# A graph-attention and slice-mixer kernel: the tail after the adjacency stream reordered, twelve turned items moved, rows of a block dealt in runs

**Profile.** How to read it: one execution, slowest core, us unless ns; L and a number is a source line. 1 busy time by engine, 2 the same in 40 slices (tenths; PEclk the granted TensorE clock), 3 DMA queues, 4 the chain that set the end, 5 groups by cost and what they waited for, 6 DMA issues and landing times.

```text
span 962.2 us, 18549 instructions
## 1 busy us (share of the span) xinstructions
PE 905.0 (94%) x5953; PEld 704.8 (73%) x5953; DVE 703.2 (73%) x1441; ACT 696.0 (72%) x1156; POOL 205.6 (21%) x152
## 2 busy tenths in 40 slices
PE   6769999999999999999999999999999997789998
PEld 6647677777777777767677767677777775568998
DVE  5989466878787868696969696968787877536334
ACT  4358698878788888888888888887879796543320
POOL 0063001222131313131313040404031324200000
PEclk9869999999999999999999999999999999879999
DMA  6858999999999999999999999999999974176844
GB/s 198 353 206 339 409 403 408 375 401 386 404 387 405 388 401 386 404 385 409 380 408 383 410 382 410 381 409 384 406 385 404 388 246 154 45 246 204 252 121 110
DMA packets 128840, 326.04 MB, mean 339 GB/s; under 512 B 7816, under 2 KB 46088, under 8 KB 128800
## 3 DMA queue, kind: packets, MB, share of 16 engines
q1 hardware_dynamic: 103984, 301.41, 82.0%
q10 hardware_dynamic: 24816, 24.12, 7.2%
HBM read 301.39 MB, written 24.12 MB: 338 GB/s over the span
## 4 chain that ended last, share of the span: by engine, by line
PE 69%; DVE 19%; issue 6%; ACT 3%; DMA 2%; POOL 1%; ACTq 0%; DVEq 0%; SPq 0%; POOLq 0%
PE acc L1071 38%; PE pair L1071 12%; PE tp L1154 9%; PE pST L1071 5%; DVE mask L1530 4%; DVE r L1765 3%; PE tp L1215 2%; DVE lg L1767 2%; ACT adjT L938 2%; DVE r L1774 2%; PE tp L1444 1%; DVE vst L1489 1%; DMA swl<-slice_weights_scratch 1%; DVE xst L1483 1%; DMA xs<-in_x_dram 1%
## 5 line engine op out<-in xcount | busy, mean ns | idle before, releaser
L938 ACT ACTIVATE adjT<-tp 128x1024 fp32r<-128x1024 uint8 x512 | 493.4, 1034 | 79.9 <-PE acc L1071 51.2
L1071 PE MATMUL acc<-adjT,ghi 128*128 128x512 f32 x1024 | 432.1, 422 | 14.5 <-ACT adjT L938 10.5
L1071 PE MATMUL acc<-adjT,glo 128*128 128x512 f32 x1024 | 402.5, 393 | 0.0
L1530 DVE TENSOR_SCALAR mask<-adj 128x2048 uint8<-128x2048 int32 x256 | 337.1, 1327 | 57.1 <-PE tp L1154 55.2
L1071 PEld LDWEIGHTS acc<-adjT,ghi 128*128 128x128 f32 x1024 | 193.3, 189 | 65.0 <-ACT adjT L938 23.0
L1071 PEld LDWEIGHTS acc<-adjT,glo 128*128 128x128 f32 x1024 | 193.8, 189 | 35.8 <-issue 3.6
L1154 PEld LDWEIGHTS tp<-identb,mask 128*128 128x128 bf16 x2048 | 117.4, 98 | 74.7 <-issue 62.2
L1154 PE MATMUL tp<-identb,mask 128*128 128x128 bf16 x2048 | 159.7, 221 | 2.1 <-DVE flag L1620 2.1
L711 POOL TENSOR_TENSOR sw<-es,r 128x1024 f32<-128x1024 f32 x29 | 76.5, 2640 | 170.4 <-DVE r L1776 170.4
L683 POOL TENSOR_TENSOR c<-c,expo 128x8 f32<-128x8 f32 x16 | 26.3, 1641 | 268.8 <-ACT c L856 268.8
L1765 DVE TENSOR_REDUCE r<-pair 128x16 f32<-128x1024 f32 x29 | 35.4, 1220 | 50.7 <-PE pair L1071 50.7
(11 more groups left out here) (349 smaller groups left out, 988.7 us busy)
## 6 DMA issues: line engine op xcount, KB each, us to landing
adj<-in_adj_dram SPq DMA_DIRECT2D x128, 2048.0 KB, 11.3
slice_weights_scratch<-sw ACTq DMA_DIRECT2D x15, 1024.0 KB, 12.3
swl<-slice_weights_scratch SPq DMA_DIRECT2D x11, 1024.0 KB, 5.9
xs<-in_x_dram SPq DMA_DIRECT2D x16, 256.0 KB, 6.5
xin<-in_x_dram ACTq DMA_DIRECT2D x16, 256.0 KB, 14.7
x_scratch<-x ACTq DMA_DIRECT2D x16, 256.0 KB, 10.1
inT<-slice_weights_scratch SPq DMA_DIRECT2D x4, 1024.0 KB, 8.3
out_dram<-lg SPq DMA_DIRECT2D x16, 256.0 KB, 2.4
```

What stands on the lines that cost most here:

```text
L938: act.activation(adjT[:, n % NAT, :], tp8[m % NTP][:, n % GPM, :], ACT.Copy, bias=-FLOOR)\
L1071: return pe.matmul(out_ap, lhsT, rhs, start=start, stop=stop)
L1530: ts(mask[:, h % NMB, :, :], adjb[q % NBUF].rearrange("p (a h j) -> p a h j", a=TA, h=MPQ)[:, :, h % MPQ, :], 0, FLOOR, ALU.is_gt, ALU.add ...
```

**Old kernel.**

| | before |
|---|---|
| median of 3 runs | 963.5 us (962.43 to 964.52) |
| the profiled execution | 963.93 us, span 962.2 us |
| PE busy, whole span | 905.0 us (94%) |
| 300 to 600 us (stream) | PE busy 295.99 us, 396 GB/s |
| 798 to 858 us (tail) | PE busy 45.72 us of 60, granted clock 0.83, 154 GB/s |
| 858 to 888 us (mixer) | PE busy 27.70 us of 30, granted clock 1.00 |
| 888 to 962 us (final pass) | PE busy 70.60 us of 74, granted clock 1.00 |

**Computes.**

```python
# x: (8192, 128) f32, adj: (8192, 8192) int32
# stage 1: x1 = x + gnn(layernorm(x), adj)
h = h_in @ W_att                          # h_in from layernorm(x), row by row
e = h @ a_att[:F_] + (h @ a_att[F_:]).T
att = softmax(where(adj > 0, e, MASK_FILL), axis=1)
h_prime = att @ h
out = expmap0(sigmoid(logmap0(proj(elu(h_prime)))))    # row by row
# stage 2: x2 = x1 + ffn(layernorm(x1))
sw = softmax((xm @ W_slice.T + b_slice) / temp)        # (rows, 8 heads, 64 slices)
st = einsum('bhnc,bhng->bhgc', fx, sw) / (sw.sum(2) + 1e-5)   # sums over ALL rows
ot = hydra(st)                                         # the "mixer", 64 slices long
out = einsum('bhgc,bhng->bhnc', ot, sw) @ out_w.T + out_b     # rows again
```

**Modification.** Three things are done together. (1) The tail's queues are reordered on all four engines. Block e's means go to two banks in two halves (`last_means`), and its exponentials, elu, layer norm, transposes (`half_bank`) and both copies of them are done by halves, each with its own semaphore (`s_ag2`, `s_rd2`, `s_ex2`, `s_y2`, `s_xn2`, `s_xT2`, `s_xH2`, `s_xL2`). On GpSimd `prepare_mixer` is split: the bias part runs ahead of the first roots, the masks between the roots, and block d's weights behind both roots and block e's deviation. (2) Four blocks of slice weights are staged ahead instead of seven: the tail turns 23 items instead of 35, the mixer 16 as before, and the final pass 11 blocks instead of 8, through the same eight slots. (3) A partition holds four neighbouring rows (row 4p+a of a block) instead of rows 128 apart, in the views of x, the adjacency, x1, the slice weights and the output.

```diff
@@ -82,9 +82,10 @@
 (A_AE, A_DT, A_BL, A_BT, A_XL, A_XT, A_SEG, A_Z) = range(1, 9)
 NFB = 4
 NFW = 15
-NPRE = 7
-NREST = 8
-TAIL_ITEMS = 35
+NPRE = 4
+NREST = 11
+NSLOT = 8
+TAIL_ITEMS = 23
...
         block = ctx.enter_context(nc.Block())
-        x_v = x.rearrange("(s a p) d -> s p a d", a=TA, p=P)
+        x_v = x.rearrange("(s p a) d -> s p a d", a=TA, p=P)
         xp_v = x.rearrange("(s c p t) d -> s p c t d", c=TA // 2, p=P, t=2)
-        adj_v = adj.rearrange("(s a p) (q j) -> s q p a j", a=TA, p=P, j=STEP)
-        x1_v = x1_d.rearrange("(s a p) d -> s p a d", a=TA, p=P)
-        sw_v = sw_d.rearrange("(s a p) g -> s p a g", a=TA, p=P)
-        out_v = out.rearrange("(s a p) d -> s p a d", a=TA, p=P)
+        adj_v = adj.rearrange("(s p a) (q j) -> s q p a j", a=TA, p=P, j=STEP)
+        x1_v = x1_d.rearrange("(s p a) d -> s p a d", a=TA, p=P)
+        sw_v = sw_d.rearrange("(s p a) g -> s p a g", a=TA, p=P)
+        out_v = out.rearrange("(s p a) d -> s p a d", a=TA, p=P)
         def wait(eng, s, v):
...
@@ -517,8 +527,11 @@
         def logit_banks(e, a):
-            late = isinstance(e, int) and (e == NSB - 2 or e == NSB - 1 and a == 1)
+            late = isinstance(e, int) and e >= NSB - 2 and a == 0
             return late_pair if late else pair[:, :]
+
+        half_bank = lambda h: (acc, pL)[h][:, 0:PAIR * P]
+        last_means = lambda h: (pW, acc)[h][:, 0:PAIR * P].rearrange("p (a d) -> p a d", a=PAIR)
...
@@ -623,10 +636,9 @@
             sp.wait_ge(s_st, NSB + 1)
             for j in range(NFB):
                 load_x1(j)
-            sp.wait_ge(s_ft, WEIGHT_ITEMS + TA * (NPRE - 1))
-            load_rest(1)
-            sp.wait_ge(s_ft, WEIGHT_ITEMS + TA * NPRE)
-            load_rest(0)
+            for i in (NPRE - 2, NPRE - 1):
+                sp.wait_ge(s_ft, WEIGHT_ITEMS + TA * (i + 1))
+                load_rest(i % 2)
...
@@ -782,14 +802,14 @@
                 d, e = NSB - 2, NSB - 1
                 deviation(d)
                 keep_factor(d)
+                prepare_bias()
                 norm_roots(e)
                 pool.memset(x1n_late[:, :, 0], 1.0).then_inc(s_x1c, 1)
-                prepare_mixer()
+                prepare_masks()
                 sigmoid_roots(e)
-                slice_weights(d, 0)
                 deviation(e)
                 keep_factor(e)
-                pool.wait_ge(s_x1n, NSB)
+                slice_weights(d, 0)
                 slice_weights(d, 1)
                 slice_weights(e, 0)
...
@@ -977,25 +997,41 @@
                 copy_acc(e, False)
                 store_x1(d)
                 load_x(e)
+                act.wait_ge(s_x1, e)
+                for h in range(2):
+                    act.wait_ge(s_rd2, h + 1)
+                    for i in range(PAIR):
+                        a = PAIR * h + i
+                        last = act.activation(ex[:, a, 1:D], last_means(h)[:, i, 1:D], ACT.Exp,
+                                              scale=c4[:, R_RS, a:a + 1])
+                    last.then_inc(s_ex2, 1)
                 copy_x1nH(d)
-                exp_means(e)
-                copies(2)
-                square_elu(e)
-                exp_logits(d, 0)
+                for h in range(2):
+                    act.wait_ge(*((s_y, NSB) if h else (s_y2, 1)))
+                    for a in range(PAIR * h, PAIR * h + PAIR):
+                        last = act.activation(ex[:, a, :], yy[:, a, :], ACT.Square, accum_out=c4[:, R_Q, a:a + 1])
+                last.then_inc(s_sy, 1)
+                act.wait_ge(s_sy, NSB)
+                act.activation(c4[:, R_Q1, :], c4[:, R_Q, :], ACT.Copy, bias=1.0).then_inc(s_q1, 1)
                 copies(6)
                 sigmoid(e)
+                exp_logits(d, 0)
                 copies(1)
+                exp_norm(e)
                 exp_logits(d, 1)
-                exp_norm(e)
-                copies(9)
+                copies(3)
                 store_x1(e)
-                copy_x1nH(e)
-                copies(7)
-                store_sw(d)
+                copies(2)
+                act.wait_ge(s_xT2, 1)
+                act.activation(x1nH[:, 0:PAIR * P], half_bank(0), ACT.Copy).then_inc(s_xH2, 1)
+                act.wait_ge(s_x1T, NSB)
+                act.activation(x1nH[:, PAIR * P:ROWS], half_bank(1), ACT.Copy).then_inc(s_x1Tc, 1)
+                copies(3)
                 exp_logits(e, 0)
                 copies(2)
                 exp_logits(e, 1)
-                copies(TAIL_ITEMS - 27)
+                store_sw(d)
+                copies(TAIL_ITEMS - 17)
             with act.Else():
                 act.wait_ge(s_is, 1)
...
@@ -1062,7 +1098,7 @@
             for r in range(NREST):
                 for a in range(TA):
                     act.wait_ge(s_fT, TA * r + a + 1)
-                    act.activation(slots[r][:, a, :], tpf[a], ACT.Copy).then_inc(s_fTc, 1)
+                    act.activation(slots[r % NSLOT][:, a, :], tpf[a], ACT.Copy).then_inc(s_fTc, 1)
         @block.tensor
...
@@ -1186,9 +1222,16 @@
                 last.then_inc(s_x1T, 1)
             def logits(e, a, sums):
-                pe.wait_ge(s_x1L, e + 1)
+                if isinstance(e, int) and e == NSB - 1 and a == 0:
+                    pe.wait_ge(s_xL2, 1)
+                else:
+                    pe.wait_ge(s_x1L, e + 1)
                 pe.wait_ge(s_y, sums)
-                if not (isinstance(e, int) and e == NSB - 1):
+                if isinstance(e, int) and e == NSB - 2:
+                    pe.wait_ge(s_lm, PAIR * e)
+                elif isinstance(e, int) and e == NSB - 1:
+                    pe.wait_ge(s_lm, PAIR * e - PAIR + a + 1)
+                else:
                     wait(pe, s_lm, PAIR * e + a)
                 banks = logit_banks(e, a)
...
@@ -1287,24 +1330,41 @@
                     for _ in range(k):
                         turn(next(turned_next))
-                aggregate(e)
+                pe.wait_ge(s_accS, NSB)
+                pe.wait_ge(s_y, NSB - 1)
+                for h in range(2):
+                    for i in range(PAIR):
+                        a = PAIR * h + i
+                        last = mm(last_means(h)[:, i, :], accS[:, a * P:(a + 1) * P], WAe[:, :])
+                    last.then_inc(s_ag2, 1)
                 turn_x1n(d)
                 turns(2)
                 logits(d, 0, e)
                 turns(2)
-                logits(d, 1, e)
-                turns(11)
+                logits(d, 1, NSB)
+                turns(10)
+                pe.wait_ge(s_x1c, 3)
+                for h in range(2):
+                    pe.wait_ge(*((s_x1n, NSB) if h else (s_xn2, 1)))
+                    pe.wait_ge(*((s_lm, PAIR * e) if h else (s_y, NSB)))
+                    for i in range(PAIR):
+                        last = pe.transpose(half_bank(h)[:, i * P:(i + 1) * P], x1n_late[:, PAIR * h + i, :],
+                                            identf[:, :])
+                    last.then_inc((s_xT2, s_x1T)[h], 1)
+                logits(e, 0, NSB)
+                logits(e, 1, NSB)
+                turns(1)
                 slices(d, 0)
                 slices(d, 1)
-                turns(3)
-                turn_x1n(e)
+                turns(2)
                 slices(d, 2)
                 slices(d, 3)
-                logits(e, 0, NSB)
-                logits(e, 1, NSB)
-                turns(TAIL_ITEMS - 18)
-                for a in range(TA):
-                    slices(e, a)
+                turns(5)
+                slices(e, 0)
+                slices(e, 1)
+                turns(TAIL_ITEMS - 22)
+                slices(e, 2)
+                slices(e, 3)
             with pe.Else():
                 for c in range(PARTS):
...
@@ -1427,7 +1487,7 @@
                 pe.wait_ge(*((s_ftc, WEIGHT_ITEMS + TA * (j + 1)) if r < 0 else (s_fTc, TA * (r + 1))))
                 if j >= 2:
                     pe.wait_ge(s_fy, j - 1)
-                swT = slots[j] if r < 0 else slots[r]
+                swT = slots[j] if r < 0 else slots[r % NSLOT]
                 for a in range(TA):
                     for c in range(KC):
                         last = mm((pW, pL)[j % 2][:, a * P:(a + 1) * P], swT[:, a, c * P:(c + 1) * P],
...
@@ -1840,20 +1900,39 @@
                 b.sinh()
                 b.residual()
                 b.statistics()
+                late = linker(chl)
+                for h in range(2):
+                    dve.wait_ge(s_ag2, h + 1)
+                    dve.reciprocal(c4[:, R_RS, PAIR * h:PAIR * h + PAIR], last_means(h)[:, :, 0]).then_inc(s_rd2, 1)
                 b.layernorm()
-                a.row_scales()
+                for h in range(2):
+                    r = slice(PAIR * h, PAIR * h + PAIR)
+                    dve.wait_ge(s_ex2, h + 1)
+                    (late if h else a.link)(ts(ex[:, r, 1:D], ex[:, r, 1:D], 1.0, -1.0, ALU.min, ALU.add))
+                    for i in range(PAIR):
+                        k = PAIR * h + i
```

(33 more changed lines are left out.)

**Estimate beforehand.** After the adjacency stream, TensorE's tail was taken as bound by a staged-load wait, then the last block's chain. Tail -18, final pass +5.25 and mixer +1.5 gave -11.3 us: 952 us, range 945 to 958.

**Effect.** Faster: a run takes 1.1% less time than it did.

The kernel after takes 953.51 us (median of four runs, 950.29 to 955.22) against 964.01 us before (four runs): ratio 0.9885, 95% interval 0.9849 to 0.9921. That is 10.5 us less. The profiled execution after took 955.22 us, its span is 953.4 us.

The account below looks back on a forecast made before the run.

Parts of the forecast that it names:

- The wait in the chain goes with the moved items: Tail: moving 12 items removes the 8.78 us load wait; unless the last block's chain shortens, the tail ends about 847.
- The chain of the last block: Tail: transposes at about 824.5 us instead of 829.4, last slice weights ready at 836 to 838 instead of 844.9.
- the first root came 1.9 us earlier: Last block's chain: halves and the earlier start bring the first root, at 808.73 us, about 1 us forward.
- the stretch from the first root to the second: Last block's chain: POOL's mask work and ScalarE's copies no longer stand before the second root and exponentials, 3 us.
- From the second root to the transposes of the second half: Last block's chain: DVE's two logits steps run ahead of it, so transposes come 1 to 2 us earlier still.
- Behind the transposes: Last block's chain: working by halves saves 1 to 2 us between the transposes and the last weights.
- The tail ends near 839, 18 us less: Tail: with last weights at 836 to 838 us, it ends near 839 instead of 857.1, 18 us less.
- Each moved block costs 1.75 us in the final pass: Final pass: TensorE never waits there, so each moved block adds 1.75 us, three add 5.25 us.
- The mixer meets the load of the third staged block: Mixer: that load is issued only when the first staged block has been turned; 1.5 us allowed.
- The sum, -18 + 5.25 + 1.5 = -11.3 us: Whole kernel: tail gain less the final pass and mixer costs gives a net -11.3 us; faster was given 0.9.
- Four neighbouring rows to a partition count nothing: Stream: adjacency keeps its 4 KB pieces, other pieces grow four times longer; TensorE busy 296 of 300 us, so no gain.
- if they slow the adjacency loads, 972 us: Stream: 3% slower adjacency loads would make it wait, costing some 20 us, 972 in all; slower was given 0.07.

**Why the prediction came out, and where its terms were off.**

The main cause of the 10.5 us is the tail between the adjacency stream and the mixer: it took 56.9 us before and 40.8 after. Two parts of the change make that together. In the tail before, TensorE's queue held 35 turned items (weights and slice weights that it transposes for later use), the last of them in front of the last block's slice sums; TensorE stood 5.5 us for loads of slice weights, and the sums began 7.5 us after their inputs were ready. Close under that bound lay the last block's own chain. With the twelve items moved alone the tail took 46.6 us and the kernel gained 4.1 us. With the new order (and four neighbouring rows to a partition) but nothing moved, the last weights were ready 36.8 us behind the stream, as after the whole change, yet the tail took 52.2 us: thirteen turned items stood between the two halves of the last sums, 2.8 us of waits for loads among them, and the mixer took 4.0 us more. That kernel gained 2.5 us. By their stages the two alone give 5.1 and 0.7 us, the whole change 10.4: each takes away one of two bounds that lie close together, and only without both is the tail short.

Point by point:

- *The wait in the chain goes with the moved items, and the chain must then get shorter or the tail ends at about 847 us.* Right. Items moved alone gave a tail of 46.55 us; added to the stream's end before, 800.2, that is 846.8. Only the "8.78 us wait" was read too large: it is the load from issue to landing, and TensorE stood 3.44 and 2.11 us for two loads while it turned items in between.
- *The chain of the last block: roots earlier, transposes near 824.5 us instead of 829.4, last weights at 836 to 838.* Right in sum, less so in its terms, and the terms as forecast (1, 3, 1 to 2 and 1 to 2 us off 844.9) give 836.9 to 838.9, not 836 to 838. Behind the stream's end the first root came 1.9 us earlier (1 was forecast), and the stretch from the first root to the second got 1.65 us shorter (3 was forecast). GpSimd's masks, which the forecast took to stand before the second root, did not hold it up: before the change they ended at 816.34 and GpSimd then waited 1.97 us for ScalarE. What went was 0.83 us in which VectorE was held beside a GpSimd multiply and 0.85 us of ScalarE's copies. From the second root to the transposes of the second half 1.5 us more came off (1 to 2 were forecast), but 1.36 of them again because a GpSimd multiply no longer ran beside VectorE's first instruction behind the root, a cause that the forecast did not have. Behind the transposes it was 2.9 us (1 to 2 were forecast). In all the transposes came 5.0 us earlier and the last weights 7.9; put on the old end of the stream, that is 824.3 and 837.0.
- *The tail ends near 839, 18 us less.* This term was mis-sized: it measured 16.1 us. The last weights came where they were forecast, and the miss lies behind them: between the last weights (838.94) and the end of the sums (842.87) lie 3.9 us, not the 1 to 3 that the forecast left, since all four of the last block's slice sums (two times 1.72 us) and a turned item (0.44 us) were still to be done by TensorE. Two losses inside the chain were not foreseen either and were made up by terms that came out larger. A GpSimd multiply for the block before the last now runs beside the last block's layer norm on VectorE, which takes 2.60 us instead of 1.02. And the last block's logits, twelve matmuls, now fall into a stretch of lower granted clock: 2.57 + 1.57 us instead of 1.41 + 1.40 before. With the multiply held back until the norm was done the tail took 38.9 us, of which 0.8 us is the norm's and 1.1 us a higher clock at the logits, so it is partly luck that this tail meets the forecast.
- *Each moved block costs 1.75 us in the final pass, 5.25 in all.* Right: 72.10 became 77.33 us, 5.23 more. TensorE waits for nothing there, so work moved there is paid in full.
- *The mixer meets the load of the third staged block, 1.5 us.* Mis-sized: the mixer took 30.66 us instead of 30.17, 0.5 more. The load was issued at 841.18 and its block was turned at 846.67; the matmuls and copies in front of that turn took nearly as long as the load.
- *The sum, -18 + 5.25 + 1.5 = -11.3 us.* Measured by stages -16.13 + 5.23 + 0.49 = -10.41. The gain in the tail was forecast 1.9 us too large and the cost in the mixer 1.0 us too large, so the sum is nearer than its terms, which is luck.
- *Four neighbouring rows to a partition count nothing; if they slow the adjacency loads, 972 us.* The first held: with the rows 128 apart again and all else as after, the kernel took 953.52 us against 953.51. The adjacency loads did land later (a median of 13.2 us against 12.2 with that alone put back, and 11.3 before), but TensorE was busy 296.18 us of 300 in the stream, so the later landing did not show in it.

**What to carry to other kernels.**

When a chain shows a load late in a stage, see first how long the engine itself stood for it (here 5.5 us in two waits, not the 8.8 us from issue to landing). Then look for the time at which the other inputs of the same end were ready: here they stood 12 us before the end, which bounded what removing the wait alone could give, and the two remedies tried singly gave together little more than half of what both gave. Work moved to a stage whose bounding engine never waits is paid at its full price there, so a move pays only if the stage it leaves gets shorter by more. When a queue is reordered, see which waits it had and what they kept apart: one dropped wait of GpSimd cost 1.6 us on VectorE and some 0.8 us of the tail. Look also for VectorE instructions that take longer than their like in other blocks: here two of 0.15 us took 1.02 and 1.52 us beside GpSimd multiplies, and moving the multiplies away gave 2.2 us of the chain.

**What the runs showed of the hardware.**

- **GpSimd and VectorE on SBUF.** Four fp32 tensor_scalar instructions of 128x127, SBUF to SBUF, took 1.02 us alone and 2.60 us with a GpSimd tensor_tensor of 2.01 us beside them; the slowest of the four took 1.92 us, the fastest 0.25. So one instruction stood still for nearly the length of GpSimd's, and the others were not slowed. Before the change two tensor_tensor instructions of 128x4 with both inputs in SBUF, 0.155 and 0.150 us in the median, took 1.02 and 1.52 us beside GpSimd multiplies, and each ended within 0.02 us of the multiply's end; in the run with only the items moved they took 1.02 and 1.52 us again. The Trainium skill, page "SBUF — State Buffer", section "SBUF: two separate sides", states that VectorE and GpSimd share a port pair under an exclusive lock, for which a VectorE instruction in a two-port mode, or with two SBUF inputs against a GpSimd instruction that reads SBUF, contends with GpSimd; whichever starts first holds it for its whole length, and the other fully blocks. The two tensor_tensor instructions agree with that rule, as they end with the multiply. The tensor_scalar agrees if it ran in a two-port mode, which no trace here shows. Not every VectorE instruction is held: after the change a tensor_reduce over PSUM, begun at 829.53 us, took 1.22 us although a GpSimd multiply ran from 829.36 to 831.26.
- **The clock in a tail of short dependent steps.** The granted clock was 1.00 from 802 to 814 us, TensorE then did 0.42 us of work in 814 to 818, and from 818 to 829.5 the clock was 0.50, its lower level (1.2 GHz). The six matmuls of the last block's first logits took 2.57 us there, the next six 1.57 us while the clock came back. The Trainium skill, page "TensorE: Matmul & The Clock Gate", section "What's actually happening", says that the throttled state is the default and activity releases it; the trace shows both steps. Before the change the clock was 0.50 too, from 822 to 826 us, but the last block's logits came later, at 1.00, and took 1.41 and 1.40 us. So 1.3 us of the chain were lost to the clock there. The runs with the rows 128 apart (2.50 and 1.40 us) and with nothing moved (2.57 and 1.59) show it too, the run with GpSimd's wait put back hardly (1.67 and 1.39).
- **Long rows in DRAM change latencies, not this kernel's time.** With four neighbouring rows to a partition the core moved the same 326.04 MB in 92,744 packets instead of 128,840; the loads of x landed in a median of 7.0 us instead of 14.7 and the stores of slice weights in 9.4 instead of 12.3, while the adjacency loads, still in 4 KB pieces, took 13.2 instead of 11.3. With only the rows put back they took 12.2, so 1 us of that goes with the rows; the kernel's time was 953.52 and 953.51 us.
